# Head of the two unmasked cross attentions: first key and query parts split by VectorE, first query placed ahead of the fourth key

## The edit

With `lean = cross and not masked` (stages 1 and 10), for pair 0 only: VectorE makes all three steps of the key's and of the query's split, the remainder straight from the PSUM bank and the bias; ScalarE no longer writes `full`, and GpSimd has no part in it; TensorE transposes the normalised tiles before the value projections, and makes two of these after the query projection; VectorE's `values(0)` comes after both splits; query 0 is placed and copied between keys 2 and 3. Transfers of later pairs stay as they are.

```diff
+    lean = cross and not masked
+    QUERIES_AT, QUERY_BEHIND = -2, 3
 # GpSimd
-                remainder(0, 1)
-                second(0, 1)
-                third(0, 1)
+                if not lean:
+                    remainder(0, 1)
+                    second(0, 1)
+                    third(0, 1)
 # VectorE
+                def split(n):
+                    v.wait_ge(S(("q_full", "k_full")[n]), 1)
+                    L(v.scalar_tensor_tensor(rest[:, n, :], ps[:, BANK_B if n else BANK_A, :], w(("bq", "bk")[n]),
+                                             parts(0, n, 0), ALU.add, ALU.subtract))
+                    L(v.tensor_copy(parts(0, n, 1), rest[:, n, :]))
+                    v.tensor_tensor(parts(0, n, 2), rest[:, n, :], parts(0, n, 1), ALU.subtract)\
+                     .then_inc(S(("q_parts", "k_parts")[n]), 1)
...
-                if not rope:
-                    values(0)
-                split_query()
+                if lean:
+                    split(1)
+                    split(0)
+                    values(0)
+                else:
+                    if not rope:
+                        values(0)
+                    split_query()
 # ScalarE
-                    whole(0, 1)
-                    first(0, 1)
-                    turned_in(0)
-                    whole(0, 0)
-                    first(0, 0)
+                    if lean:
+                        a.wait_ge(S("k_proj"), 1)
+                        first(0, 1)
+                        turned_in(0)
+                        a.wait_ge(S("q_proj"), 1)
+                        first(0, 0)
+                    else:
...
                 for gp in range(GP // 2):
+                    if lean and gp == QUERY_BEHIND:
+                        copy_query(0)
                     a.wait_ge(S("keys_placed"), gp + 1)
...
-                    if 0 <= s - QUERIES_AT - 1 < GP:
-                        gp = s - QUERIES_AT - 1
-                        a.wait_ge(S("queries_placed"), gp + 1)
-                        a.activation(qs[:, 0, gp, :], ps[:, QUERY_BANKS[gp], :], ACT.Copy).then_inc(S("q_ready"), 1)
+                    if lean <= s - QUERIES_AT - 1 < GP:
+                        copy_query(s - QUERIES_AT - 1)
 # TensorE
                     project(0, BANK_B, "wk", kvT(0), "k_proj")
-                    project_values(0, FIRST_V, range(PT))
-                    turn_normed(0)
+                    if lean:
+                        turn_normed(0)
+                        project_values(0, FIRST_V, range(0, 2))
+                    else:
+                        project_values(0, FIRST_V, range(PT))
+                        turn_normed(0)
...
                     project(0, BANK_A, "wq", hT[:, :], "q_proj")
+                    if lean:
+                        project_values(0, FIRST_V, range(2, PT))
                 for gp in range(GP // 2):
+                    if lean and gp == QUERY_BEHIND:
+                        place_query(0)
                     place_key(gp)
...
-                    if 0 <= s - QUERIES_AT < GP:
+                    if lean <= s - QUERIES_AT < GP:
                         place_query(s - QUERIES_AT)
```

More of the change, by code:

```diff
@@ L380, in attend8 @@
     QUERY_BANKS = (BANK_A, BANK_T, BANK_V, BANK_B, BANK_V, BANK_V, BANK_B, BANK_B)
-    QUERIES_AT = -2
+    QUERIES_AT, QUERY_BEHIND = -2, 3
     ROPE_BANKS = (BANK_A, BANK_B, BANK_M, BANK_M + 1)
@@ L929, in _, with copy_query @@
                         centre(0, t, 0, xn[:, t, :], "xn_ready")
-                    whole(0, 1)
-                    first(0, 1)
-                    turned_in(0)
-                    whole(0, 0)
-                    first(0, 0)
+                    if lean:
[5 more added lines that the diff above has]
+                    else:
+                        whole(0, 1)
+                        first(0, 1)
+                        turned_in(0)
+                        whole(0, 0)
+                        first(0, 0)
+                def copy_query(gp):
+                    a.wait_ge(S("queries_placed"), gp + 1)
+                    a.activation(qs[:, 0, gp, :], ps[:, QUERY_BANKS[gp], :], ACT.Copy).then_inc(S("q_ready"), 1)
                 for gp in range(GP // 2):
+                    if lean and gp == QUERY_BEHIND:
+                        copy_query(0)
                     a.wait_ge(S("keys_placed"), gp + 1)
```

## What the kernel has to compute

```python
def cross_attention(x, ctx, Wq, bq, Wk, bk, Wv, bv, Wo, bo):   # 16 heads of 8
    q = split_heads(layernorm(x) @ Wq + bq)
    k = split_heads(ctx @ Wk + bk)
    v = split_heads(ctx @ Wv + bv)
    p = softmax(q @ k.T / sqrt(8))
    return x + merge_heads(p @ v) @ Wo + bo
```

## The kernel as it stood

| | before |
|---|---|
| median of 3 runs | 1799.84 us (1798.55 to 1801.0) |
| profiled execution, its own time | 1797.65 us |
| span of that execution | 1795.6 us |
| PE busy | 1403.7 us (78%) |
| DVE busy | 1238.8 us (69%) |
| ACT busy | 918.2 us (51%) |
| POOL busy | 338.6 us (19%) |
| granted TensorE clock, mean | 0.877 |
| head of stage 1, first matmul to first maximum | 235.49 to 248.17 us |
| head of stage 10, the same | 1603.63 to 1617.10 us |

### One profiled run, no edit

The page is one execution under the profiler, slowest core; times in us unless marked ns, Lnnn a source line. Parts: engine busy times, 40 slices in busy tenths (PEclk is TensorE's granted clock), DMA queues, the critical chain, the costliest instruction groups (busy, mean ns, idle before and its releaser), DMA issues. The chain is left out here.

```text
span 1795.6 us, 31792 instructions
## 1 busy us (share of the span) xinstructions
PE 1403.7 (78%) x10666; PEld 853.3 (48%) x10666; DVE 1238.8 (69%) x4823; ACT 918.2 (51%) x2002; POOL 338.6 (19%) x360
## 2 busy tenths in 40 slices
PE   5998979962865769994455799999983995778984
PEld 2454434441753534442244456666652884444442
DVE  7888469965347768997666676777765224659987
ACT  4564357641322346655622587777761442127766
POOL 3320012112533135300021000000002333302200
PEclk9999999985997779996577899999995997669996
DMA  3210012111661012200010000000003573002200
GB/s 129 68 42 2 0 25 54 37 36 50 171 137 27 12 53 62 60 6 20 1 61 1 13 7 11 9 7 7 1 1 109 165 199 95 27 18 54 54 2 24
DMA packets 59361, 83.41 MB, mean 46 GB/s; under 512 B 8065, under 2 KB 46209, under 8 KB 58689
## 3 DMA queue, kind: packets, MB, share of 16 engines
q1 hardware_dynamic: 54208, 71.15, 13.2%
q0 software_dynamic: 4992, 10.23, 2.9%
HBM read 51.18 MB, written 9.18 MB: 34 GB/s over the span
## 5 line engine op out<-in xcount | busy, mean ns | idle before, releaser
L872 ACT ACTIVATE L_xattn_probs<-ps 128x1024 f32<-128x1024 f32 x192 | 196.6, 1024 | 101.1 <-PE ps L1065 99.6
L713 DVE TENSOR_REDUCE maxs<-ps 128x4 f32<-128x1024 f32 x128 | 156.5, 1223 | 15.3 <-PE ps L1041 14.1
L3499 ACT ACTIVATE wide_pr<-wide_sc,wide_nm 128x256 f32<-128x256 f32 x256 | 127.0, 497 | 13.3 <-DVE wide_nm L3427 12.7
L1081 PE MATMUL ps<-L_xattn_probs,values 128*32 128x256 f32 x1536 | 122.1, 391 | 1.7 <-ACT L_xattn_qs L944 1.7
L1575 POOL DMA_INDIRECT moe_xs<-normed,moe_table x92 | 87.1, 947 | 155.7 <-PE ps L1605 73.4
L3422 DVE COPY wide_prT<-ps 128x512 f32<-128x512 f32 x64 | 44.2, 691 | 84.4 <-PE ps L3540 84.4
L707 DVE CUSTOM_DVE_ANT_0 L_xattn_masked_scores<-ps,L_xattn_maskQ 128x256 bf16<-128x256 f32 x256 | 93.2, 420 | 9.8 <-PE ps L1041 8.7
L3397 DVE CUSTOM_DVE_ANT_0 wide_sc<-ps,wide_mask 128x256 f32<-128x256 f32 x256 | 93.3, 419 | 3.3 <-PE ps L3525 2.2
L1041 PE MATMUL ps<-keys,L_xattn_qs 64*128 64x256 bf16 x768 | 75.3, 274 | 22.3 <-DVE maxs L713 11.4
L2004 DVE SCALAR_TENSOR_TENSOR moe_z_sb<-ps,moe_wt,moe_a_sb 128x256 f32<-128x256 f32 x46 | 22.3, 484 | 93.7 <-ACT moe_a_sb L2035 93.7
L707 DVE CUSTOM_DVE_ANT_0 L_attn_masked_scores<-ps,L_attn_maskQ 128x128 bf16<-128x128 f32 (+1 forms) x256 | 76.0, 353 | 3.9 <-PE ps L1041 3.7
(11 more groups left out here) (629 smaller groups left out, 3632.8 us busy)
## 6 DMA issues: line engine op xcount, KB each, us to landing
moe_wt<-in_packed_experts SPq DMA_DIRECT2D x23, 707.0 KB, 4.3
moe_wt<-in_packed_experts SPq DMA_DIRECT2D x23, 384.0 KB, 3.8
keys<-L_xattn_k_parts SPq DMA_DIRECT2D x54, 128.0 KB, 2.6
L_xattn_qs<-L_xattn_q_parts SPq DMA_DIRECT2D x54, 128.0 KB, 2.4
expert_out<-moe_y SPq DMA_DIRECT2D x46, 128.0 KB, 1.8
weights<-in_packed_L_xattn SPq DMA_DIRECT2D x2, 1316.0 KB, 7.1
keys<-L_attn_k_parts SPq DMA_DIRECT2D x18, 128.0 KB, 2.6
L_attn_qs<-L_attn_q_parts SPq DMA_DIRECT2D x18, 128.0 KB, 2.4
```

Source lines behind the costliest of these rows:

```text
L713: v.tensor_reduce(nm, ps[:, BANK_M:BANK_M + 2, :].rearrange("p j (t n) -> p j t n", t=2), AX.X, ALU.max, negate=True).then_inc(S("m_used"), 1)
L872: a.activation(probs[:, s % RING, :, :, :].rearrange("p j t n -> p j (t n)"), ps[:, BANK_P:BANK_P + 2, :], ACT.Exp, scale=HD ** -0.5)\
L1081: mm = pe.matmul(ps[32 * j:32 * j + 32, BANK_V, q0:SEQ], V[:, m % 2 * PT + 2 * b + kt, (g % GROUPS) * 4 + j, :], probs[:, (2 * g + j // 2) ...
L3499: ins = a.activation(pr[:, s % 3, j, qt, :], sc[:, s % 2, j, qt, :], ACT.Exp, bias=nm[:, s % 2, n:n + 1], accum_out=sums[:, s % 2, n:n + 1])
```

## Expected

The prediction took TensorE to be last in the heads of stages 1 and 10 and counted its idle time: 1.0 + 0.7 = 1.7 us off 1799.84 us gives 1798.1 us, range 1795.6 to 1800.4 us.

## Timing with the edit

New time over old: 0.9969, so close to no change.

| | before | after |
|---|---|---|
| median of 16 runs | 1799.36 us | 1792.63 us |
| ratio of the runs, 95% interval | | 0.9969 (0.9958 to 0.9980) |
| profiled execution, its own time | 1797.65 us | 1792.43 us |
| span of that execution | 1795.6 us | 1790.5 us |
| granted TensorE clock, mean | 0.877 | 0.881 |

By the ratio of the runs the kernel became faster by 0.31%, 5.6 us (3.6 to 7.6); the medians lie 6.7 us apart. One run of before at 2348 us is left out of the ratio as disturbed.

What follows compares the result with a forecast made beforehand.

Steps and rivals of the forecast that it cites:

- only the heads matter and nothing multiplies or gives back: Heads of stages 1 and 10: the change acts only there, later pairs are untouched, nothing downstream returns the 1.7 us.
- VectorE has the key parts ready some 1.5 us sooner: Stage 1 head: VectorE's three split steps need at most 2.07 us against GpSimd's 3.12 us, without ScalarE's 0.69 us copy.
- TensorE's idle time is the measure of the gain in stage 1: Stage 1 head: TensorE idled 1.53 us, 0.5 us of it comes back, gain about 1.0 us.
- in stage 10 the full clock would come at the same moment as before: Stage 10 head: the later level comes near 1612.4 us whatever is before it, so 0.7 us gain at most.
- The strongest way to slower: Heads of stages 1 and 10: a denser head gets the full clock 3.5 us later, costing 1.75 us twice, 1801.6 us.
- the other direction: Clock in the heads of stages 1 and 10: the same effect reversed could take 2 us more off.

Runs made afterwards that it cites:

- second comparison: The whole change once more, nothing edited, against the kernel before on the same chip: 1794.82 us against 1798.51 us, ratio 0.9973 (0.9958 to 0.9988).

## Looking back

### Why the prediction missed

The main cause of the outcome is the heads of the two unmasked cross attentions, from the first matmul to the first maximum, and within them two things. TensorE's waits for ScalarE's copy and for GpSimd's split are gone or down to 0.3 us, and without the first of these gaps the chip grants TensorE's full clock (2.4 GHz, otherwise 1.2 GHz) sooner. With stage 1 run eleven times and stage 10 once, and no other difference between the two kernels, the change took 23.3 us off 2080.09 us, 1.94 us a head, and the mean head shrank by 1.8 us. Heads that ran wholly at the full clock shrank from 11.31 and 11.40 us to 10.04 us, 1.3 us; a pair that got it 4.7 us after the first matmul shrank by 1.0 us, and one that got it near 3 us after it by 1.1 us. So of the 1.8 us, 1.0 to 1.3 us are the waits and 0.5 to 0.8 us are clock.

That the clock's part comes from the gaps, and not from chance of the start, is seen in heads for which the clock fell at a like moment ahead of the first matmul: where it fell 0.7 to 1.1 us ahead, it was full again 9.1 to 9.6 us after the first matmul in four unchanged heads, 5.7 and 6.0 us after it in two changed ones, and 6.0 and 6.1 us after it in two of the unchanged kernel with its 0.69 us gap filled with useless matmuls. This filling shortened the mean head by 0.5 us. For the real kernel with its two heads 1.80 to 1.94 us a head makes 3.6 to 3.9 us, as an estimate: its heads may start otherwise. The prediction had 1.7 us, and the measurements said 5.6 us (3.6 to 7.6) and, in a second comparison, 4.9 us (2.2 to 7.6).

- **That only the heads matter and nothing multiplies or gives back: held.** In the twelve-head kernels the stretches between heads took 136.9 and 137.0 us.
- **That VectorE has the key parts ready some 1.5 us sooner: held.** In stage 1 they were ready 7.20 us after the first matmul before and 5.48 us after, 1.7 us sooner.
- **That TensorE's idle time is the measure of the gain in stage 1, about 1.0 us: held where the clock rose at the same moment.** The profile after has 0.89 us there, and the pair of the twelve-head kernels 1.0 us. But the idle time was read at one clock only. In heads at the full level the projections are done sooner, the wait for GpSimd is 1.83 us instead of 0.84 us, and the gain is 1.3 us.
- **That in stage 10 the full clock would come at the same moment as before, 8.8 us after the first matmul, whatever the work ahead of it, and hence at most 0.7 us of gain there: this is the step that failed.** The head of stage 10 went from 13.47 to 10.95 us in the traces, 2.52 us, and the full clock from 8.8 to 2.9 us after its first matmul. Part of that is taken to be chance of the start: over twelve heads the mean gain is 1.8 us, and in pairs with like starts the rise came 3.3 to 3.5 us sooner, not 5.9 us. Part is the change: of twelve unchanged heads eight were at half the clock 6.5 to 8.0 us after their first matmul, of twelve changed ones none. In five of the eight the rise came late; in three the clock, full at first, fell during TensorE's wait for GpSimd.
- **The strongest way to slower, that a denser head gets the full clock later: not what happened.** With the whole change it was full for good 6.0 us after the first matmul at the latest over twelve heads, against 9.6 us. The prediction named the other direction as worth up to 2 us more, and gave it no place in the sum. The fear was not empty: with the split undone and only TensorE's order and the early query kept, the clock of stage 1 rose at 8.2 us, where before and after had it at 4.8 us from the same start.
- **The range, 1795.6 to 1800.4 us, left room for a gain of 4.2 us only.** The medians of the unchanged kernel in these comparisons lay between 1797.6 and 1799.8 us, so their scatter does not explain 1792.63 us. With the 2 us for an earlier clock, which the prediction priced and left out, its sum would have been 3.7 us, near the 3.6 to 3.9 us that two heads give. Beyond that it is open; single runs of the unchanged kernel lay between 1791.6 and 1803.6 us, which makes tenths of a percent hard to pin down.

That the split or TensorE's order alone carries the gain was my next guess, and no run bears it out. With the order put back alone the kernel took 1797.36 us and with the split put back alone 1798.79 us, both beside 1797.60 us of before; their heads took 12.8 and 13.1 us in the mean, between the unchanged and the changed ones. Each half leaves a wait. With the order put back, the keys' placement started 1.0 us sooner in stage 10 than in an unchanged head that also had the full clock from 3.2 us on, and the head took the same 12.04 us, as TensorE then waited 0.81 us for the first query's parts. What the early placement of the first query brings by itself was not tried. Filling the gap in the full kernel gave a ratio of 1.0012 (0.9998 to 1.0025) where the twelve-head kernel gave 8.5 us less; over two heads that would be 1.4 us less, outside the interval, and this difference isn't explained. The 1 to 2 us between two heads' worth and the gains of 5.6 and 4.9 us stay open as well; both intervals include 3.6 to 3.9 us, the first only just, so there may be nothing to explain.

### To carry to other kernels

After a stretch of idleness, count the costs of a stage's head at both levels of TensorE's clock: at the lower one the projections hide another engine's work, at the full one that engine is last. A wait of some tenths of a microsecond among the first matmuls can cost more than itself, because it can postpone the full clock, here by 3.3 to 3.5 us. It need not: where the clock had fallen 2.2 or 0.2 us ahead of the head, the same wait postponed nothing. So compare heads that start alike. Where a stage's gain is smaller than the scatter of the runs, repeat the stage many times in one execution of both kernels: twelve heads turned 0.2 to 0.3% into 1.1%, with the ranges of the runs far apart.

### What the runs showed of the hardware

Without any change in the code TensorE's granted clock was very different from head to head of one execution: of twelve unchanged heads it was full throughout in two, full from 3.2 and 4.7 us after the first matmul in two, and full for good only from 8.1 to 9.6 us in eight, none between. With the 0.69 us gap filled, or with the change, it was full from 6.1 us at the latest. In three unchanged heads the level fell from 2.4 to 1.2 GHz during a wait of 2 us for GpSimd, behind the 0.8 us one for ScalarE; in two others with waits of 0.7 or 0.8 and 1.8 us it stayed full. Most of the 3 us or so at the lower level then lay in the placements. The Trainium skill's page "TensorE: Matmul & The Clock Gate", section "What's actually happening", says that the point of transition is not tied to the start of a kernel and varies by some 0.5 us. These traces agree that it varies, but by far more, and between the heads of one execution: from 3.2 to 9.6 us after the first matmul, with heads of 11.31 to 13.78 us.

The same VectorE remainder took 0.69 us from the fp32 copy in SBUF and 0.75 us as a `scalar_tensor_tensor` straight from the PSUM bank, and it saved ScalarE a 0.67 us copy; GpSimd took 1.16 us for it.
